# Two tiles of split parts for the weight chunks prepared in attention 1, with the raw chunks in the place of the raw values

**Profile.** One profiled execution on the slowest core, in us unless ns is written; L12 is line 12 of the kernel. 1 busy time (PEld: TensorE's weight loads), 2 busy tenths in 40 slices (PEclk: granted clock), 3 DMA queues, 4 the chain that ended last, 5 costly groups with the idle time before them and its releaser, 6 DMA issues. The chain is left out here.

```text
span 2521.2 us, 36251 instructions
## 1 busy us (share of the span) xinstructions
PE 1974.3 (78%) x10825; PEld 1603.0 (64%) x10825; DVE 1226.8 (49%) x2625; ACT 815.5 (32%) x1315; POOL 1017.3 (40%) x795
## 2 busy tenths in 40 slices
PE   4568979887763544878665788889999879999995
PEld 2247767766551333555433567679999778989995
DVE  7855563322215554788654467634444333434442
ACT  3451111133321444565544511113333222323331
POOL 5344555433433555565654110103343233433331
PEclk8779989998985776888876889999999889999998
DMA  8575756977645445221442200065647889474444
GB/s 288 161 251 159 250 172 227 308 213 205 165 78 169 115 118 140 38 36 32 95 134 92 100 28 26 1 239 148 150 86 214 279 223 285 88 216 86 78 81 105
DMA packets 130433, 370.56 MB, mean 147 GB/s; under 512 B 20456, under 2 KB 24424, under 8 KB 125080
## 3 DMA queue, kind: packets, MB, share of 16 engines
q1 hardware_dynamic: 83320, 264.33, 33.2%
q0 software_dynamic: 33600, 79.73, 17.0%
q10 hardware_dynamic: 13344, 24.32, 2.7%
HBM read 209.93 MB, written 149.74 MB: 143 GB/s over the span
## 5 line engine op out<-in xcount | busy, mean ns | idle before, releaser
L1577 PE MATMUL ps<-f_wb,f_xThi 128*128 x2088 | 541.7, 341 | 38.9 <-issue 30.8
L1693 POOL DMA_INDIRECT y_scratch<-f_yo,f_rows x150 | 238.7, 1591 | 496.1 <-ACT f_yo L1421 291.9
L1577 PEld LDWEIGHTS ps<-f_wb,f_xThi 128*128 128x128 f32 x2088 | 375.6, 194 | 67.3 <-issue 57.9
L1577 PE MATMUL ps<-f_wb,f_xTlo 128*128 x1044 | 348.4, 334 | 0.0
L723 POOL TENSOR_TENSOR a_elo<-a_e,a_ehi 128x768 f16<-128x768 f32 x128 | 219.8, 1722 | 233.0 <-ACT a_ehi L780 231.6
L1596 PE MATMUL ps<-f_wb,f_hThi 128*128 (+2 forms) x822 | 281.5, 424 | 19.9 <-DVE f_hTlo L1904 19.9
L1672 POOL DMA_INDIRECT f_xg<-xn_scratch,f_rows x150 | 160.0, 1067 | 214.9 <-PE ps L1561 158.7
L1922 DVE TENSOR_TENSOR f_g<-ps,f_bb 128x352 f32<-128x352 f32 x111 | 58.2, 525 | 344.5 <-PE ps L1577 277.3
L827 PE MATMUL ps<-a_qs,a_ks 98*128 98x512 f32 x256 | 109.6, 519 | 139.1 <-ACT a_ehi L780 136.5
L1421 ACT ACTIVATE f_yo<-ps,f_share 128x512 f32<-128x512 f32 x150 | 103.4, 689 | 305.1 <-PE ps L1596 181.9
L1577 PEld LDWEIGHTS ps<-f_wb,f_xTlo 128*128 128x128 f32 x1044 | 202.0, 193 | 0.0
(11 more groups left out here) (239 smaller groups left out, 3889.7 us busy)
## 6 DMA issues: line engine op xcount, KB each, us to landing
f_wb<-w_scratch SPq DMA_DIRECT2D x16, 2816.0 KB
w_scratch<-f_stage_up SPq DMA_DIRECT2D x27, 1024.0 KB
w_scratch<-a_stage_up SPq DMA_DIRECT2D x25, 1024.0 KB, 5.3
f_stage_raw<-in_f_w_dram SPq DMA_DIRECT2D x29, 768.0 KB, 7.3
a_stage_raw<-in_f_w_dram SPq DMA_DIRECT2D x25, 768.0 KB, 7.2
f_wb<-w_scratch SPq DMA_DIRECT2D x16, 1024.0 KB
w_scratch<-f_stage_down SPq DMA_DIRECT2D x108, 128.0 KB
w_scratch<-a_stage_down SPq DMA_DIRECT2D x100, 128.0 KB, 2.2
```

The costliest lines, as they stand in the source:

```text
L1577: mm = pe.matmul(out, xt[:, b % 2, k, :], weights(at, w, k, low), start=(m == 0), stop=(m == 3 * KD - 1))
L1693: pool.indirect_dma_start(y_d, bass.IndirectOffsetOnAxis(ap=rows_of[:, b:b + 1], axis=0), yo[:, b % 3, :], None, bounds_check=ROWS + P - 1 ...
```

**Old kernel.**

| | before |
|---|---|
| median of 3 runs | 2535.16 us |
| profiled execution, its own time | 2522.98 us |
| its span | 2521.2 us |
| mean granted TensorE clock | 0.886 of full |
| busy PE, DVE, ACT, POOL | 1974.3, 1226.8, 815.5, 1017.3 us |
| attention 1's exponentials | from 815.77 us to about 1367 us |
| raw chunk of attention 1, issue to landing | 7.2 us |
| up store of attention 1, issue to landing | 5.3 us |
| a down store, issue to landing | 2.2 us |

**Computes.**

```python
def _L1_xattn_ref(q, k, v, Wc, bc):          # q: layernorm(x); k, v: ctx_512 (4, 512, 128)
    # 16 heads in 4 groups, head dim 32
    scores = jnp.einsum('bghsd,bgtd->bghst', qh, kh) * scale
    probs = jax.nn.softmax(scores, axis=-1)
    out = jnp.einsum('bghst,bgtd->bghsd', probs, vh)
    ...
    return out @ Wc.T + bc

def _L1_ffn_ref(x, ..., w1, b1, w2, b2, w3, b3, ...):   # 16 experts, top 6, H = 352
    ...
    h = jax.nn.silu(xf @ W1.T + B1) * (xf @ W3.T + B3)
    out = h @ W2.T + B2
    ...

x = x + jnp.tanh(g_xattn[0]) * _L0_xattn_ref(_layernorm(x, axis=-1), ctx_512, ...)
x = x + jnp.tanh(g_ffn[0]) * _L0_ffn_ref(_layernorm(x, axis=-1), ...)
x = x + jnp.tanh(g_xattn[1]) * _L1_xattn_ref(_layernorm(x, axis=-1), ctx_512, ctx_512, ...)
x = x + jnp.tanh(g_ffn[1]) * _L1_ffn_ref(_layernorm(x, axis=-1), ...)
```

**Change tried.** A stage now always has two tiles of up parts, and its number of down tiles is a parameter, `downs`, 2 if nothing is said. Attention 0 and attention 1 take two down tiles, the mixture of layer 0 takes one (and has two up tiles, as before). In attention 1 the raw chunks lie in memory that the raw values (`vraw`, `vres`) occupy until the values are split, so their first two loads come after `v_ready` and are issued behind the first maxima.

```diff
--- before.py
+++ after.py
@@ -132,19 +132,19 @@
         class Stage:
 
 
-            def __init__(self, scope, name, ups=2):
-                self.ups = ups
-                self.raw = sb(scope, name + "raw", [P, 2, 1536])
-                self.up = sb(scope, name + "up", [P, ups, 4, 512], F32R)
-                self.down = sb(scope, name + "down", [P, 2, 512], F32R)
-                self.raw_in = [scope.enter_context(nc.semaphore(f"{name}raw_in{i}")) for i in range(2)]
-                self.up_out = [scope.enter_context(nc.semaphore(f"{name}up_out{i}")) for i in range(ups)]
-                self.hi_done, self.lo_done, self.down_out = (
-                    scope.enter_context(nc.semaphore(name + n)) for n in ("hi", "lo", "down_out"))
+            def __init__(self, scope, name, downs=2, raw=None):
+                self.downs = downs
+                self.raw = sb(scope, name + "raw", [P, 2, 1536]) if raw is None else raw
+                self.up = sb(scope, name + "up", [P, 2, 4, 512], F32R)
+                self.down = sb(scope, name + "down", [P, downs, 2, 512], F32R)
+                self.raw_in, self.up_out, self.down_out = (
+                    [scope.enter_context(nc.semaphore(f"{name}{n}{i}")) for i in range(2)]
+                    for n in ("raw_in", "up_out", "down_out"))
+                self.hi_done, self.lo_done = (scope.enter_context(nc.semaphore(name + n)) for n in ("hi", "lo"))
 
             def part(self, i, w, low):
 
-                at = self.up[:, i % self.ups, :, 256 * low:256 * low + 256]
+                at = self.up[:, i % 2, :, 256 * low:256 * low + 256]
                 return at.rearrange("p s (k w j) -> p w k s j", k=KD, w=2)[:, w, :, :, :]
 
             def source(self, i, w):
@@ -161,14 +161,14 @@
                 for w in pieces:
                     if w == 0:
                         eng.wait_ge(self.raw_in[i % 2], 16 * (i // 2 + 1))
-                        if i >= self.ups:
-                            eng.wait_ge(self.up_out[i % self.ups], 16 * (i // self.ups))
+                        if i >= 2:
+                            eng.wait_ge(self.up_out[i % 2], 16 * (i // 2))
                     if w < 2:
                         copy(self.part(i, w, 0), self.source(i, w)).then_inc(self.hi_done, 1)
                     else:
-                        if i >= 1:
-                            eng.wait_ge(self.down_out, 16 * STRIPS * i)
-                        copy(self.down[:, 0, :], self.raw[:, i % 2, 1024:1536]).then_inc(self.hi_done, 1)
+                        if i >= self.downs:
+                            eng.wait_ge(self.down_out[i % self.downs], 16 * STRIPS * (i // self.downs))
+                        copy(self.down[:, i % self.downs, 0, :], self.raw[:, i % 2, 1024:1536]).then_inc(self.hi_done, 1)
 
             def low(self, eng, i, pieces=range(3)):
 
@@ -178,8 +178,9 @@
                         eng.tensor_tensor(self.part(i, w, 1), self.source(i, w), flt(self.part(i, w, 0)),
                                           ALU.subtract)
                     else:
-                        eng.tensor_tensor(self.down[:, 1, :], self.raw[:, i % 2, 1024:1536],
-                                          flt(self.down[:, 0, :]), ALU.subtract).then_inc(self.lo_done, 1)
+                        eng.tensor_tensor(self.down[:, i % self.downs, 1, :], self.raw[:, i % 2, 1024:1536],
+                                          flt(self.down[:, i % self.downs, 0, :]),
+                                          ALU.subtract).then_inc(self.lo_done, 1)
 
             def store(self, sp, i, layer, chunk):
                 pairs_of = 2 * MOE[layer]["NB"]
@@ -188,16 +189,17 @@
                 sp.wait_ge(self.lo_done, i + 1)
                 for s in range(STRIPS):
                     sp.dma_start(w2_d[layer][e0 + s, r:r + 32, blk // 4, :],
-                                 flt(self.down[32 * s:32 * s + 32, :, :].rearrange("p h d -> p (h d)"))
-                                 ).then_inc(self.down_out, 16)
+                                 flt(self.down[32 * s:32 * s + 32, i % self.downs, :, :].rearrange("p h d -> p (h d)"))
+                                 ).then_inc(self.down_out[i % self.downs], 16)
                 sp.dma_start(w13_d[layer][e0:e0 + 4, :, blk, :].rearrange("s p n -> p s n"),
-                             flt(self.up[:, i % self.ups, :, :])).then_inc(self.up_out[i % self.ups], 16)
+                             flt(self.up[:, i % 2, :, :])).then_inc(self.up_out[i % 2], 16)
 
             def stored(self, sp, n):
 
-                for i in range(self.ups):
-                    sp.wait_ge(self.up_out[i], 16 * ((n + self.ups - 1 - i) // self.ups))
-                sp.wait_ge(self.down_out, 16 * STRIPS * n)
+                for i in range(2):
+                    sp.wait_ge(self.up_out[i], 16 * ((n + 1 - i) // 2))
+                for i in range(self.downs):
+                    sp.wait_ge(self.down_out[i], 16 * STRIPS * ((n + self.downs - 1 - i) // self.downs))
 
         PREPARED = [(0, c) for c in range(MOE[0]["chunks"])] + [(1, c) for c in range(MOE[1]["chunks"])]
         LAST = len(PREPARED) - LATER
@@ -507,6 +509,8 @@
         xc = sb(ctx, "a1_xc", [P, 2, TB, P])
         qhi = sb(ctx, "a1_qhi", [P, 2, S], F32R)
         qlo = sb(ctx, "a1_qlo", [P, 2, S], F32R)
+        with ExitStack() as over:
+            later_raw = sb(over, "a1_later_raw", [P, 2, 1536])
         vraw = sb(ctx, "a1_vraw", [P, NT, DC])
         vres = sb(ctx, "a1_vres", [P, NT, DC])
         v3 = sb(ctx, "a1_v3", [P, NT, GROUPS, VC + 1], BF16)
@@ -523,7 +527,7 @@
         wcT = sb(ctx, "a1_wcT", [P, KD, D])
         bc = sb(ctx, "a1_bc", [P, D])
         t_out = sb(ctx, "a1_tout", [P, D])
-        stage = g["Stage"](ctx, "a1_stage_", ups=1)
+        stage = g["Stage"](ctx, "a1_stage_", raw=later_raw)
 
         def sem(name):
             return ctx.enter_context(nc.semaphore("a1_" + name))
@@ -639,9 +643,10 @@
                 sp.dma_start(bc[:], a["a1_bc"].to_broadcast([P, D])).then_inc(par_in, 16)
                 strips(0, 0)
                 strips(1, 1)
+                maxima(0, 0)
+                sp.wait_ge(v_ready, 1)
                 for i in range(2):
                     stage.load(sp, i, *later(i))
-                maxima(0, 0)
 
                 def keep(u, n):
                     i = chunk_of(u, n)
@@ -1143,7 +1148,7 @@
             ahi = sb(early, tag + "ahi", [P, 2, 2, S], F32R)
             alo = sb(early, tag + "alo", [P, 2, 2, S], F32R)
             if layer == 0:
-                stage = g["Stage"](early, tag + "stage_")
+                stage = g["Stage"](early, tag + "stage_", downs=1)
 
         with ExitStack() as late:
             wb = sb(late, tag + "wb", [P, 3 * SIZE + 512], F32R)
```

**Predicted.** ScalarE's store waits were taken to set attention 1's pace, with GpSimd's work as each unit's floor; gains of 38, 18 and 28 us less about 4 us, together 80 us, gave 2453 us, range 2425 to 2483 us.

**Outcome.** Change in run time: -3.2%.

The changed kernel takes 2448.78 us (median of 4 runs, 2442.55 to 2453.6), beside 2529.51 us for the kernel before (median of 4 runs, 2517.46 to 2536.43). The ratio is 0.9684, 95% interval 0.9636 to 0.9733: about 80 us less. The profiled executions of the two have spans of 2521.2 and 2448.2 us, 73.0 us apart.

What follows compares the result with a forecast made beforehand.

Steps and rivals of the forecast that it cites:

- in a unit's middle: Attention 1, middle of a chunk-preparing unit: gain is GpSimd's idle time, 8.14 us of a 10.51 us wait.
- a second wait, for the keys' load: Attention 1, unit's edge: keys' load queued by SyncE behind the chunk's store leaves 13.40 us of idleness, no store awaited.
- GpSimd as the floor: Attention 1, units preparing chunks: GpSimd busy 25.45 us of 45.00 us, the least a unit can take.
- two waits for the store: Attention 1: each of eight chunk-preparing units waits in its middle and at its edge; 14 waits, 138.7 us, should go.
- the first exponentials of the next unit: Attention 1, unit's edge: the only gain there, about 2 us.
- units 0 to 3: Attention 1, first four chunk-preparing units: about 9 to 10 us gained each, 38 us.
- Units 12 to 15: Attention 1: units 12 and 13 gain 18 us; 14 and 15, loading no keys, reach GpSimd's floor, 28 us.
- The late first loads of raw chunks: Attention 1 start: first raw loads issued about 812 us, needed at 817.59, 7.2 us to land; costs about 4 us.
- the gross sum: Attention 1: gains of 38, 18 and 28 us in chunk-preparing units, before the 4 us cost.
- The way to the other side: Attention 1, unit turns: keys' strips and maxima land late, 14 waits return at 11 us or more; about 2550 us; slower 0.02.

**Why the prediction was right, and where its terms were off.**

**The cause.** In the kernel before, each chunk's first high part waited on ScalarE until the store of the last chunk had left the only tile of up parts: 14 waits, 138.7 us, and the other engines stood with it. The second up tile ended these waits, and that is the whole gain. With one up tile put back and all else of the change kept, the waits were 14 and 135.2 us again and the kernel took 2526.71 us beside 2523.09 us for the kernel before (ratio 1.0009, 0.9993 to 1.0025). With two up tiles and, in attention 1, one down tile the ratio to before was 0.9689, beside 0.9684 for the full change.

**The size, 2453 us forecast and 2448.78 us measured.** The prediction did not credit all 138.7 us. It said that in a unit's middle only GpSimd's idle time could be won, 8.14 us, since it is busy all the rest, and that at a unit's edge a second wait, for the keys' load, stood behind the first. Both held. The units that have both waits and load keys became 8.15 to 8.71 us shorter each, and the stop in the middle vanished from GpSimd's timeline. At the edge the time from GpSimd's last low part to the keys' copy was 10.3 us before and 10.1 us after. ScalarE's waits for the keys grew from 28.5 to 55.5 us, so 27.0 us of the 138.7 us only changed their name. Its waits for scores and maxima from TensorE, and one behind VectorE, grew by another 30.7 us. With the keys' load issued ahead of the store the keys' waits fell to 6.7 us and the kernel took 2407.35 us, 39.3 us less than the one timed beside it with two up tiles, one down tile in attention 1 and the keys' load in its old place.

**GpSimd as the floor.** It is busy 25.3 us of a unit. A unit with chunks took 45 us before, 37 us after the change, and 28 to 29 us with the keys loaded earlier. The floor was named rightly, but the change alone does not reach it where keys are loaded.

**Terms that were off.**
- The prediction gave each of the eight units with chunks two waits for the store. That would be 16, and there were 14: none stood at the edge behind unit 3 or behind unit 15.
- At each edge the prediction counted about 2 us for the first exponentials of the next unit, as if they stood behind the store's wait. They do not. ScalarE's timeline of the kernel before at the edge of units 2 and 3 has them ahead of it:

```profile
940.45 1.01 ACT L780 ACTIVATE a_ehi<-ps 128x1024 f16<-128x1024 f32 x1
952.99 0.62 ACT L167 CAST a_stage_up<-a_stage_raw 128x512 fp32r<-128x512 f32 x1 [11.52 <-DMA w_scratch<-a_stage_up]
956.38 0.62 ACT L736 CAST a_ks<-a_kraw 96x512 fp32r<-96x512 f32 x1 [2.77 <-DMA a_kraw<-in_ctxT_dram]
```

So the edge gave next to nothing. At the four edges after units 0 to 3, GpSimd's last low part to the keys' copy took 10.3 to 10.6 us before and 10.1 to 10.5 us after, and the best edge gave 0.4 us. A unit gave 8.07 to 8.71 us instead of 9 to 10 us, and units 0 to 3 gave 33.7 us instead of 38.
- Units 12 to 15 gave 38.6 us instead of 46. Unit 12 gave 8.15 us, and units 13 to 15 gave 30.4 us instead of 37. Four of the five waits in this last stretch were 6.84 to 9.45 us long, shorter than the 10.5 us that the prediction had read in unit 3; the five together were 42.0 us, of which 30.4 us came off. The prediction had GpSimd at its floor in units 14 and 15, and it was not there yet at the edge from unit 13 to 14: ScalarE stood 9.11 us for its next scores, behind VectorE and not for a store or a load, and GpSimd stood 5.75 us with it:

```profile
1252.02 1.02 ACT L781 ACTIVATE a_e<-ps 128x1024 f32<-128x1024 f32 x1 [9.11 <-DVE a_elo L1018]
1254.03 1.65 POOL L728 TENSOR_TENSOR a_elo<-a_e,a_ehi 128x768 f16<-128x768 f32 x1 [5.75 <-ACT a_ehi L785]
```

- The late first loads of raw chunks were given 4 us, from an issue at about 812 us and the median of 7.2 us to landing. By these two numbers the chunk lands at 819.2 us, 1.6 us after it was needed (817.59 us), not 4. They cost nothing: the first copy began 1.82 us after the first exponentials in both traces (815.77 and 817.59 us before, 821.04 and 822.86 us after). The first chunk had landed at most 5.27 us after its issue, which was at 817.59 us in the changed kernel; the 7.2 us is a median over loads of which most follow a store. The keys' copy waited 1.71 us behind these loads, but the second exponentials still came 5.4 us after the first in both.
- With 72.3 us in the chunks' units against 84 us in the gross sum, and no cost against it, the trace gives less than the 80 us forecast, though the medians gave 80.7 us. The units without chunks were 2.92 us shorter and the medians differ by 7.7 us more than the profiled pair, which no term of the change explains; the kernel before spreads from 2517.46 to 2536.43 us. Thirteen later runs of it had a median of 2523.09 us, which lies 74.3 us above the changed kernel's 2448.78 us, close to the 73.0 us of the traces. The forecast time stands on a median of three runs, 2535.16 us (less 80 us that is 2455 us, not 2453), which was 12 us above those thirteen. The nearness to 2453 us is in part luck.

**The way to the other side** had strips and maxima landing late at every turn, as much as had been won. That came only in a small part. The changed kernel's waits from 817 to 960 us, nearly four units:

```profile
PE ps L817 <- DMA a_qs<-a_qlo: 10.4, 4, 3.3
...
PE ps L832 <- DMA a_qs<-a_mlo: 9.3, 4, 3.3
```

TensorE waited 1.7 to 3.3 us a unit for the maxima's rows, a wait that the kernel before did not have from 817 to 1001 us, and about as long as before (9.5 us, 4 times, from 817 to 1001 us) for the strips. Neither stands in the way of what GpSimd has to do meanwhile, or the units would not have lost the full 8.14 us of its idle time.

The Trainium skill, Perfetto Trace Analysis, section "Optimization Strategy", says that a gap which repeats on the engine that should be saturated can mean too few buffers for the next tile ("Consistent bubbles"). The trace agrees: GpSimd's stop of 8 us in the middle of each unit with chunks, behind ScalarE's waits, went with one more up tile. It is not the only cause of such a gap: the keys' waits, one at each edge, repeated as well, and a change of issue order alone removed most of them, from 55.5 to 6.7 us.

**What to carry to other kernels.**

A wait for a buffer is worth what the next wait behind it leaves: before a tile is doubled, follow the engine past the wait to the next thing that it needs, and subtract. Here 138.7 us of waits gave 73 to 81 us, because GpSimd's work took up part of it and the keys' load, queued by SyncE behind a store that waits for GpSimd, held every edge for 10 us. A small load whose buffer has long been free belongs ahead of a large store that has to wait for data; moving it cost no memory and gave 39.3 us more. And double only the buffer that is waited for: of the two tiles added in attention 1, the down tile took away 2.8 us of waits and nothing of the time that the runs could tell.

**What the runs showed of the hardware beyond that.**

- How long a small transfer takes depends on what was issued just ahead of it. The same 64 KB keys' load lands 1.9 us (median) after its issue in units without chunks, 5.6 us (median from 918 to 975 us) behind a store and a raw load, and 2.0 us once it is issued ahead of them.
- VectorE got slower as the units got shorter. Its subtraction of 128x256 elements took 739 ns on average from 840 to 950 us before and 1009 ns in the same stretch after, while the maxima's reductions stayed at 682 and 680 ns. The subtraction reads two tiles in SBUF, as GpSimd's do. Of the kernel before:

```profile
892.04 0.41 DVE L1013 TENSOR_TENSOR a_elo<-a_e,a_ehi 128x256 f16<-128x256 f32 x1
897.57 1.70 POOL L723 TENSOR_TENSOR a_elo<-a_e,a_ehi 128x768 f16<-128x768 f32 x1
897.68 1.87 DVE L1013 TENSOR_TENSOR a_elo<-a_e,a_ehi 128x256 f16<-128x256 f32 x1
```

The one at 892.04 us began between two operations of GpSimd and took 0.41 us. The one at 897.68 us began inside one of GpSimd's subtractions and ended 0.28 us after it. From 840 to 950 us, 12 of 20 before and 13 of 24 after took 0.41 to 0.45 us; they began outside GpSimd's operations, or less than 0.2 us before the end of one. The other 8 and 11 took 0.70 to 1.90 us, and each ended 0.27 to 0.29 us after the GpSimd operation inside which it had begun. The Trainium skill, SBUF — State Buffer, section "SBUF: two separate sides", says that VectorE operations with two SBUF inputs and GpSimd operations that read SBUF share one pair of ports, and that the later one is blocked for the whole instruction. The trace agrees: all 19 long ones waited for GpSimd's operation to end. What this costs in the kernel's time was not tried.
- TensorE's granted clock in a unit with chunks rose from 0.69 of full speed to between 0.73 and 0.82 as the stops got shorter; it is on the level of 2.4 GHz for more of the stretch.
